# A graph network's edge sort with two send buffers, and its first layer's softmax statistics from a pass over padded tiles

## The diff under test

Five things change. The sort has two send buffers (records and places), used in turn, and a wait that concerns the group two back; for each tile one comparison over all tiles up to it takes the place of two; ScalarE starts the copies of edge features once the records are in. The count by target keeps only the number of edges of each block of 128 targets. The node stage no longer scatters target scores, and the lookup of windows is gone. The four stages of the statistics go, and `gat_stats` comes: it has the form of the later attention passes, with maxima carried from tile to tile, gathers the source's 8 scores for each padded edge, spreads the target's scores by one-hot matmuls in three bf16 parts, and sums weights and maxima by target in the accumulator. `gat_totals` then takes reciprocals and stores. Masks of the later stages come from sums instead of ranks.

```diff
+def pairs_ahead(eng, count, body):
+
+    body(0, 0, True, False)
+    body(1, 1, False, False)
+    pairs = (count - 1) // 2
+    if pairs > 1:
+        with eng.Fori(1, pairs) as h:
+            body(h * 2, 0, False, False)
+            body(h * 2 + 1, 1, False, False)
+    for g in range(2 * pairs, count):
+        body(g, g % 2, False, g == count - 1)
...
+def count_windows(m, which):
...
+                with dve.Fori(0, turns) as c:
+                    for k in range(2):
+                        dve.wait_ge(hots_used, c * 2 + k + 1)
+                        dve.tensor_tensor(hot_hi[:, k], across(m.column[:, 0:NT], U),
+                                          wide(hi[:, bass.ds(c * (2 * U) + k * U, U)], NT), ALU.is_equal
+                                          ).then_inc(hots_ready, 1)
+                dve.wait_ge(counted, 1)
...
+                    for k in range(2):
+
+                        pe.wait_ge(hots_ready, c * 2 + k + 1)
+                        for u in range(U):
+                            ins = pe.matmul(ps[0:NT, 0, 0:1], hot_hi[:, k, u, :], one16[:], start=False, stop=False)
+                        ins.then_inc(hots_used, 1)
...
 def sort_by_src(m, next_rank):
...
             def _(pool):
-                def turn(g, first):
+                def turn(g, par, first, last):
                     hold(pool, weights_ready, (g + 1) * SLOTS, spare)
                     hold(pool, places_ready, g + 1, spare)
                     for t in range(CHUNKS):
                         pool.indirect_dma_start(
                             out=m.rec_by_src,
-                            out_offset=bass.IndirectOffsetOnAxis(ap=pos_i[:, t:t + 1], axis=0),
-                            in_=rec_out[:, t, :], in_offset=None).then_inc(sent, 16)
-                turns(pool, G, turn)
-                pool.wait_ge(sent, 16 * CHUNKS * G)
+                            out_offset=bass.IndirectOffsetOnAxis(ap=pos_i[:, par, t:t + 1], axis=0),
+                            in_=rec_out[:, par, t, :], in_offset=None).then_inc(sent[par], 16)
+                pairs_ahead(pool, G, turn)
+                for par in range(2):
+                    pool.wait_ge(sent[par], 16 * CHUNKS * ((G + 1 - par) // 2))
...
+                act.wait_ge(rec_in, 16)
                 for j in range(CHUNKS):
                     act.dma_start(m.attr_rows[:, j * G * P:(j + 1) * G * P].rearrange("f (g p) -> f g p", p=P),
...
-                    if not first:
-                        act.wait_ge(sent, g * (16 * CHUNKS))
+                    until(act, sent[par], (g - par) * (8 * CHUNKS))
...
-                            if t:
-                                dve.tensor_scalar(same[:, t, 0:t * P], ps[:, b % 2, 0:t * P], col, 0.0,
-                                                  ALU.is_equal, ALU.add, accum_out=part[:, 1, c:c + 1])
                             last_op = dve.scalar_tensor_tensor(
-                                same[:, 0, t * P:(t + 1) * P], ps[:, b % 2, t * P:(t + 1) * P], col, earlier[:],
-                                ALU.is_equal, ALU.mult, accum_out=part[:, 0, c:c + 1])
+                                same[:, t, 0:(t + 1) * P], ps[:, b % 2, 0:(t + 1) * P], col,
+                                earlier[:, (STEP - 1 - t) * P:], ALU.is_equal, ALU.mult, accum_out=part[:, 0, c:c + 1])
                         ch.link(last_op)
...
+                    until(dve, sent[par], (g - par) * (8 * CHUNKS))
+                    ch.link(take(dve, rec_out[:, par, :, 0:2], rec[:, bass.ds(g * CHUNKS, CHUNKS), :]))
+                    dve.tensor_tensor(pos_i[:, par], pos[:], spare_row[:], ALU.add).then_inc(places_ready, 1)
+                pairs_ahead(dve, G, turn)
...
+def gat_stats(m, name, acc):
...
+            @blk.gpsimd
+            def _(pool):
+                def step(g, k, i, has):
+                    if i % SLOTS == 0:
+                        hold(pool, idx_in[i // SLOTS], (g + 1) * 16, spare)
+                    until_then(pool, lifted, k - RING + 1, spare)
+                    for t in range(STEP):
+                        at = (i % SLOTS) * STEP + t
+                        pool.indirect_dma_start(
+                            out=rows[:, i, t, :], out_offset=None, in_=m.t_ssrc,
+                            in_offset=bass.IndirectOffsetOnAxis(ap=idx[:, i // SLOTS, at:at + 1], axis=0)
+                        ).then_inc(gathered[i], 16)
+                pipeline(pool, K, RING, 0, step)
...
+                def expand(k, b):
+                    at = tile_values(m, pe, win[0:1, bass.ds(k * STEP, STEP)], NT - 1)
+                    pe.wait_ge(hot_ready, k + 1)
+                    until(pe, lifted, k - 1)
+                    for t in range(STEP):
+                        for n in range(3):
+                            ins = pe.matmul(ps[:, b % 2, t * H:(t + 1) * H], hot[:, b % 2, t, :],
+                                            own3[:, bass.ds(at[t], 1), n, :].rearrange("p o c -> p (o c)"),
+                                            start=n == 0, stop=n == 2)
+                    ins.then_inc(expanded, 1)
+                    until(pe, selected, k)
+                    for t in range(STEP):
+                        ins = pe.transpose(part[:, t * P:(t + 1) * P], hot[:, b % 2, t, :], m.ident16[:])
+                    ins.then_inc(turned, 1)
...
+                    if has(k, -LAG):
+                        c, slot = k - LAG, (i - LAG) % RING
+                        own, group = slot // SLOTS, g * 2 + slot // SLOTS - 2 * (i < LAG)
+                        pe.wait_ge(selected, c + 1)
+                        if slot % SLOTS == 0:
+                            pe.wait_ge(weights_ready, group + 1)
+                            pe.matmul(fade_ps, sel[:, slot, 0, :], fades[:, own, :], start=True, stop=True
+                                      ).then_inc(fading, 1)
+                        until(pe, added, (c - 1) * STEP)
+                        for t in range(STEP):
+                            ins = pe.matmul(sums(slot, t), sel[:, slot, t, :], shares[:, own, (slot % SLOTS) * STEP + t, :],
+                                            start=True, stop=True)
+                        ins.then_inc(summed, 1)
...
+                def find(k, slot, turn):
+                    b = slot % SLOTS
+                    dve.wait_ge(place_in[b], (turn * 2 + slot // SLOTS + 1) * 16)
+                    until(dve, turned, k - 1)
+                    dve.tensor_scalar(hot[:, slot % 2].rearrange("p t e -> p (t e)"), place[:, b, :], m.lane[:, 0:1],
+                                      None, ALU.is_equal).then_inc(hot_ready, 1)
+                def lift(g, k, slot):
+                    c, b, now = coef[:, slot % 2], slot % SLOTS, g * 2 + slot // SLOTS
+                    dve.wait_ge(gathered[slot], (g + 1) * (16 * STEP))
+                    dve.wait_ge(expanded, k + 1)
+                    until(dve, leaked, k - 1)
+                    dve.tensor_tensor(c, rows[:, slot], ps[:, slot % 2, 0:STEP * H].rearrange("p (t h) -> p t h", h=H),
+                                      ALU.add).then_inc(lifted, 1)
+                    dve.wait_ge(lifted, k + 1)
+                    if b == 0:
+                        until(dve, dots_turned, now - 1)
+                    dve.scalar_tensor_tensor(dots[:, slot // SLOTS, b * STEP:(b + 1) * STEP, :], c, SLOPE, c, ALU.mult,
+                                             ALU.max).then_inc(leaked, 1)
+                def tops(q, par, turn):
+                    dve.wait_ge(score_kept, q + 1)
+                    dve.wait_ge(flags_in[par], (turn + 1) * 32)
+                    dve.tensor_tensor_scan(top[:], flags[:, par, 0, :], score[:], LOW, ALU.add, ALU.max
+                                           ).then_inc(scanned, 1)
+                    dve.wait_ge(scanned, 2 * q + 1)
+                    dve.tensor_tensor_scan(peak[:, ::-1], flags[:, par, 1, ::-1], top[:, ::-1], LOW, ALU.add, ALU.max
+                                           ).then_inc(scanned, 1)
+                    dve.wait_ge(scanned, 2 * q + 2)
+                    dve.tensor_tensor(ends[:], across(tile_of[:], 2), wide(peak[:, 0:P:P - 1], CHUNKS), ALU.mult
+                                      ).then_inc(ends_ready, 1)
+                def chain_tiles(q, par):
+                    dve.wait_ge(linked, q + 1)
...
+                def weigh(q, par):
+                    dve.wait_ge(back, q + 1)
...
+                    dve.tensor_tensor(share[:], score[:], peak[:], ALU.subtract).then_inc(diff_ready, 1)
+                    dve.scalar_tensor_tensor(mark[:], flags[:, par, 1, :], 1.0 / LOW, peak[:], ALU.mult, ALU.mult
+                                             ).then_inc(mark_ready, 1)
+                def add(c, slot, at, group):
+                    dve.wait_ge(summed, c + 1)
+                    for t in range(STEP):
+                        spot = acc[:, bass.ds(at[t], 1), :].rearrange("p o c -> p (o c)")
```

(152 more changed lines are left out.)

622 lines of the change are left out of this document (189 added, 433 removed).

## The program it belongs to

```python
def _L0_gnn_ref(x, edge_indices, W, src_attn, dst_attn):
    src, dst = (edge_indices[0], edge_indices[1])
    h = (x @ W).reshape(n, NUM_HEADS, HEAD_DIM)      # 8 heads of 16
    s_src = (h * src_attn).sum(-1)
    s_dst = (h * dst_attn).sum(-1)
    coef = s_src[src] + s_dst[dst]
    coef = jnp.where(coef >= 0, coef, NEG_SLOPE * coef)
    m = jax.ops.segment_max(coef, dst, num_segments=n)
    v = jnp.exp(coef - m[dst])
    s = jax.ops.segment_sum(v, dst, num_segments=n)
    v = v / s[dst]
    msgs = h[dst] * v[:, :, None]
    out = jax.ops.segment_sum(msgs, src, num_segments=n)
    return out.reshape(n, NUM_HEADS * HEAD_DIM)
...
x = _layernorm(x + _L0_gnn_ref(x, edge_index, ...), axis=-1)
x = _layernorm(x + _L1_gnn_ref(x, edge_index, edge_attr_8, ...), axis=-1)
x = _layernorm(x + _L2_gnn_ref(x, edge_index, ...), axis=-1)
x = _layernorm(x + _L3_gnn_ref(x, edge_index, edge_weight, edge_attr_50, ...), axis=-1)
```

## The kernel as it stood

| what | value |
|---|---|
| time, median of 3 runs | 18956.35 us (18956.27 to 18969.03) |
| profiled execution, its time | 18936.73 us |
| its span | 18934.9 us |
| TensorE, VectorE, GpSimd, ScalarE busy | 60%, 57%, 55%, 17% of the span |
| mean granted TensorE clock | 0.709 |
| copies of edge features issued at the sort's start, time of ScalarE's queue | 241.56 us |

### Profiler output for the unedited kernel

One profiled execution on the slowest core, in us unless ns is written; L12 is line 12 of the kernel. 1 busy time (PEld: TensorE's weight loads), 2 busy tenths in 40 slices (PEclk: granted clock), 3 DMA queues, 4 the chain that ended last, 5 costly groups with the idle time before them and its releaser, 6 DMA issues. The chain is left out here.

```text
span 18934.9 us, 332792 instructions
## 1 busy us (share of the span) xinstructions
PE 11277.1 (60%) x74859; PEld 9527.6 (50%) x74860; DVE 10715.0 (57%) x34120; ACT 3238.1 (17%) x9305; POOL 10342.8 (55%) x10587
## 2 busy tenths in 40 slices
PE   4413666634555426666637777732788872677773
PEld 4313555533555315666536666622666661455553
DVE  9925888852222345555556666656666665555544
ACT  0001111110000011111102222200222221233331
POOL 0023666645777517777616666601777760577770
PEclk9955666655555555555569999955999995788885
DMA  0032000002111133333424444411333332344441
GB/s 7 6 79 76 8 8 8 8 8 43 8 8 8 6 46 88 90 91 90 79 72 125 126 126 126 123 32 36 76 78 77 77 75 49 87 97 97 97 92 33
DMA packets 1856472, 1165.86 MB, mean 62 GB/s; under 512 B 1042902, under 2 KB 1707998, under 8 KB 1854564
## 3 DMA queue, kind: packets, MB, share of 16 engines
q0 software_dynamic: 394784, 615.62, 14.8%
q1 hardware_dynamic: 1010340, 432.85, 9.8%
q10 hardware_dynamic: 451232, 116.06, 2.6%
HBM read 1061.88 MB, written 147.77 MB: 64 GB/s over the span
## 5 line engine op out<-in xcount | busy, mean ns | idle before, releaser
L1498 POOL DMA_INDIRECT s_rows<-t_xl,s_rec x1760 | 1732.9, 985 | 1550.9 <-DMA s_rec<-src_slots 810.5
L1498 POOL DMA_INDIRECT s_rows<-t_kv,s_rec x1760 | 1711.7, 973 | 1272.8 <-issue 515.4
L2071 POOL DMA_INDIRECT s_rows<-t_h,s_idx x1760 | 1717.8, 976 | 1106.9 <-DMA s_idx<-src_slots 571.1
L846 POOL DMA_INDIRECT rec_by_src<-sort_rec_out,sort_pos_i x1664 | 1684.8, 1012 | 1076.3 <-issue 513.2
L1874 POOL DMA_INDIRECT s_rows<-t_gat,s_rec x1760 | 1721.6, 978 | 566.5 <-issue 535.3
L1050 POOL DMA_INDIRECT e_got_rows<-t_ssrc,e_rec x1664 | 1571.1, 944 | 818.5 <-issue 458.3
L1776 DVE TENSOR_TENSOR acc<-acc,ps 128x136 f32 (+1 forms) x3520 | 1050.6, 298 | 672.9 <-PE ps L1661 206.0
L1661 PE MATMUL ps<-s_msg,s_sel 128*128 128x136 f32 (+1 forms) x7040 | 1085.0, 298 | 372.6 <-DVE acc L1776 139.2
L1598 PE MATMUL ps<-s_hot,own 128*128 128x128 bf16 x10560 | 1247.1, 231 | 0.1
L1661 PEld LDWEIGHTS ps<-s_msg,s_sel 128*128 128x128 f32 x7040 | 913.1, 193 | 483.3 <-issue 293.5
L1108 PE MATMUL ps<-e_win,e_onehot 128*128 128x8 f32 x3328 | 754.0, 356 | 538.2 <-DVE e_onehot L1146 538.1
(11 more groups left out here) (424 smaller groups left out, 26118.2 us busy)
## 6 DMA issues: line engine op xcount, KB each, us to landing
s_place<-place_rows SPq DMA_DIRECT2D x1760, 128.0 KB
s_attr<-attr_rows SPq DMA_DIRECT2D x1760, 25.0 KB
attr_rows<-in_edge_attr ACTq DMA_DIRECT2D x16, 2600.0 KB
tile_rec<-rec_rows SPq DMA_DIRECT2D x1792, 2.0 KB
s_rows<-t_gat,s_rec POOLq DMA_INDIRECT x1760
s_rows<-t_kv,s_rec POOLq DMA_INDIRECT x1760
s_flags<-flag_rows SPq DMA_DIRECT2D x220, 128.0 KB
s_rows<-t_xl,s_rec POOLq DMA_INDIRECT x1760
```

The lines of the kernel that those rows point to most:

```text
L846: pool.indirect_dma_start(out=m.rec_by_src, out_offset=bass.IndirectOffsetOnAxis(ap=pos_i[:, t:t + 1], axis=0), in_=rec_out[:, t, :], in_o ...
L1498: pool.indirect_dma_start(out=rows[:, i, t, :], out_offset=None, in_=table, in_offset=bass.IndirectOffsetOnAxis(ap=other, axis=0)).then_in ...
L2071: pool.indirect_dma_start(out=rows[:, i, t, :], out_offset=None, in_=m.t_h3, in_offset=bass.IndirectOffsetOnAxis(ap=idx[:, i // SLOTS, (i ...
```

## On the chip

The edit saved 4.2% of the run time.

The changed kernel takes 18,168.22 us (median, 18,144.94 to 18,174.97) against 18,958.39 us before (four runs of each): a ratio of 0.958, 95% interval 0.9567 to 0.9594, or 790 us less. The profiled execution took 18,174.12 us, with a span of 18,172.0 us, 762.9 us less than the profiled one before.

A forecast was written before the change was run, and what follows sets the result against it. The prediction took each stage's own limit to count, as stages run one after another on one core; savings of 240 + 110 + 40 + 280 + 390 = 1,060 us gave 17,900 us, range 17,700 to 18,200.

The forecast's parts named there:

- five terms: Whole kernel: savings of 240 (count by target), 110 (first node stage), 40 (window lookup), 280 (sort) and 390 us (statistics).
- Statistics, forecast 390 us less: Statistics stages: GpSimd bounds the new pass, 1,760 gathers at 157 per 200 us, about 2,330 us instead of some 2,720.
- The prediction's own marks, 4,400 and 7,110 us: Old statistics: approximate start and end of scores, scans, regrouping and a node stage, put at some 2,720 us.
- 566.5 us that it called issue in the value pass: Value pass before the change: issue time of its gathers, said to have hardly any other idle time.
- The way to slower: Statistics pass bound by engine round trips, 3,350 us (630 more), and sort gains nothing: 19,200 us; chance of slower 0.03.
- Count by target, forecast 240 us less: Count by target: VectorE-bound, keeps only 98 of 98 + 128 comparison columns, so 430 us falls to 190.
- First node stage, forecast 110 us less: First node stage: without the 98 small scatters, each of 14 turns loses some 8 us.
- Lookup of windows, forecast 40 us less: Window lookup: dropping it saves about 40 us.
- Sort, forecast 280 us less: Sort: two send buffers let GpSimd set the pace at 21.0 us a group, 2.7 us less in 104 groups.
- the merged one was counted among the reasons for the gain: Sort: with two buffers and a 610 ns compare merged away, VectorE falls to about 19.3 us a group.
- The copies of edge features, said to stay ahead of the sort: Ahead of the sort: the 241.56 us in which ScalarE's queue issues these copies stay.

## Looking back

### Why the prediction was right in its direction and range, and wrong in the sort

The prediction summed five terms to 1,060 us less and gave 17,900 us with a range of 17,700 to 18,200; 790 us less and 18,168 us came, inside the range, 32 us from its upper end. The statistics pass gave 33 us more than its forecast; without them the time would have been 18,201 us, so it is partly luck that it lies inside. The main cause of the gain is the statistics pass, with 423 of the 763 us by which the profiled spans differ, and the count by target, with 224. The main cause of the shortfall is the sort.

- **Statistics, forecast 390 us less: right.** The prediction took GpSimd to bound the new pass at the value pass's rate of 157 gathers in 200 us, and the statistics to fall from 2,720 to 2,330 us. The pass issues 160, and the stages fell from 2,696 to 2,273 us. (The prediction's own marks, 4,400 and 7,110 us, are 2,710 us apart, and of the 566.5 us that it called issue in the value pass, 535.3 are.) The work beside the gathers was expected to be narrow: VectorE is busy 83 of 200 us, where the value pass has 106, but TensorE 144, where it has 135. That gathers are the bound was shown: with half of them left out the pass fell from 2,259 to 1,721 us, and GpSimd then waited 625 us for VectorE. The way to slower, a pass held by round trips like the last attention pass and 630 us longer than the old stages, did not come about: what lies behind the gathers comes into play only at a pass 24% shorter. Its price was misread, too. Of the 1,550.9 us that the attention pass's gathers wait, 810.5 are one wait before the first of them; the gathers run for 2,472 us, 230 us more than the 2,242 us forecast for the new ones, so at that pace the statistics would still have become shorter.
- **Count by target, forecast 240 us less: right in mechanism, a little large.** VectorE is still the limit, busy 198 of 220.6 us; the stage fell from 444.6 to 220.6 us, where the prediction had 430 and 190.
- **First node stage, forecast 110 us less: the term was too large.** It counted the time of the scatters, 8 us in each of 14 turns. But the stores of the other results run beside the scatters, and their buffers must be free before the next turn too. In the changed kernel the next turn's matmuls begin 7.0 us after VectorE's last operation (740.2 to 747.2 us), although the next input lands 3.7 us after its issue at 740.5. That leaves the three stores, issued up to 742.2 us: the program has VectorE wait for them before it lets TensorE begin. A turn still takes 16.0 us where it had taken 20.4, and the stage fell by 70.5 us.
- **Lookup of windows, forecast 40 us less:** 33.4 us.
- **Sort, forecast 280 us less: this step failed.** The prediction said that with two send buffers GpSimd sets the pace at 21.0 us a group. It looked at GpSimd and VectorE and did not price SyncE's queue, which issues the sort's loads of weights and, between them, small copies of tiles for a later stage. There, four weight loads and 16 copies of padded tiles take 23.5 us a group, back to back. So the sort went from 2,895 to 2,850 us, 46 us less; ScalarE waits 106 of 200 us for weights that stand in the queue behind the copies. With the copies moved to a stage of their own, the changed sort took 2,251 us from its first scatter to its last where it had taken 2,434, and GpSimd waited only for its own issue, at 21.6 us a group. That is 0.6 us over the forecast pace, too: 0.4 of it are the single scatters, which had become longer (1,035 ns for 1,010). The old sort without the copies took 2,480 us, as it had with them (2,483). Second buffer and merged comparison are thus worth 229 us together when the queue is free, and 49 us when it is not: two limits lay at nearly the same place, 23.8 and 23.5 us a group, and the change took away the upper one. With the old sort put back whole, the kernel took 18,237 us, or 0.9603 of the kernel before against 0.9580 for the whole change, a difference of 0.2% where the forecast gain would have made 1.5%. That the sort gains nothing stood in the prediction's way to slower, without a reason; 46 us come close to it.
- **The comparisons:** the merged one was counted among the reasons for the gain. With the copies apart, two buffers and the old two comparisons took 2,210 us, 270 less than one buffer and 41 less than two buffers and the merged one: the second buffer gives the whole gain, and the merged comparison costs some of it. It takes VectorE's busy time down (from 186 to 165 of 200 us), but VectorE did not set the pace.
- **The copies of edge features, said to stay ahead of the sort:** right; the first scatter comes 263 us after the stage's start before and 261 after.

The Trainium skill, in "DMA: Bandwidth & Descriptors", section "Issuing engines are not separate DMA queues", says that initiating DMAs on several engines saves only the sequencer's time for initiating them, which it calls usually small relative to the DMA itself. Here that time was the limit: the 1,792 copies of 2 KB took 2,356 us of one queue in a stage of their own, 1.31 us each, while the DMA engines were 2% busy; in the middle of the sort they were 6% busy. The same page's section "Rules for kernel authors" in the Trainium skill advises to coalesce many small transfers into a large one; no run here tries that.

What stays open: why all other stages together took 40 us more (0.3% of their time), seen in one profiled execution of each kernel. Some of it may be spread between executions, as the profiled ones differ by 763 us and the medians by 790. Copies issued from a queue with time to spare, which would show what the whole change is worth in a faster kernel, were not tried.

### What to carry to other kernels

A queue that only issues DMAs is an engine with a pace of its own: before a wait is taken away, add up the issue time of every queue in that loop, since a queue whose rounds follow each other without a gap is the next limit even where no row of the old kernel blames it. A change to the visible limit gives back no more than the distance to that next one, here 49 of 229 us. Before an idle time is used as a price, take out the wait before the first of the group, which belongs to the stages ahead: here 810.5 of 1,550.9 us. For a pass that replaces others, the rate of a sister pass with the same number of gathers was a good price; with half the gathers left out, the next limit showed only 24% lower.

### What the runs showed of the hardware that was not expected

- One small copy between two places in DRAM whose address comes from a register costs its issuing queue 1.06 us when four follow each other (4.22 us for four), and 1.31 us each over a whole loop with the loads of the registers (2,356 us for 1,792).
- Scatters on GpSimd are longer beside the merged comparison: 1,035 ns on average with it and 1,010 ns without, with the copies apart; 1,036 and 1,010 ns in the sort of the changed kernel and of the kernel before. Over 1,664 scatters 25 ns are 42 us, as much as the 41 us by which the two sorts with the copies apart differ. What in the wider VectorE operations does it was not tried.
